# The end of an AdaLN and ternary feed-forward kernel, rebuilt: one quantisation for two tiles, weighing by GpSimd in halves, four swish buffers

## The diff under test

It acts on what follows the last attention unit. The two tiles of a quarter are weighed, measured and scaled in one operation each on VectorE (`end_quantise`), and both are rounded before the products of either begin. All copies `h_hi` of quarter b are ScalarE's and all `h_lo` VectorE's. GpSimd weighs all eight hidden halves (`end_weigh`), into buffers of their own. The swish has four buffers instead of two, and three pairs of PSUM banks take turns for the eight products. The turn of x2 goes ahead of `ffn2(a, 0)`, which waits for the low parts later. Both hidden tiles of b are rounded by VectorE, and the last quarter tile is kept by VectorE beside ScalarE. Statistics of the hidden rows are held apart for odd and even quarters, and a constant is folded into alpha once.

```diff
-        end_z_banks = (proj_bank, att_bank, proj_bank, wide_bank, att_bank, proj_bank, wide_bank, proj_bank)
+        end_z_banks = [(proj_bank, att_bank, wide_bank)[i % 3] for i in range(len(END_Z))]
         end_ffn1_bank = (att_bank[1], att_bank[0])
         end_half_bank = ((out_bank, wide_bank[0]), proj_bank)
+        end_turn_bank = wide_bank[1]
...
-                    if b == NQ - 2:
-                        pe.wait_ge(h_lo_dve, 2)
                     if b >= 1:
                         pe.wait_ge(hq_kept, 2 * b if b == NQ - 2 else 2 * b - 1)
                 tok = slice(t * P, (t + 1) * P)
+                lows = ((h_lo_made, (MT // 2) * (b + 1) - 2), (h_lo_dve, 2)) if b == NQ - 2 else (
+                    (h_lo_made, (MT // 2) * (b + 1)),)
                 three_pass(turn_bank[:, t * D:(t + 1) * D],
                            [(h_hi[:, m, tok], h_lo[:, m, tok], f2_hi[:, m, :], f2_lo[:, m, :])
                             for m in range(MT)],
-                           late=("lhsT", h_lo_made, (MT // 2) * (b + 1) - (2 if b == NQ - 2 else 0)) if t == 0 else None,
-                           ).then_inc(ffn2_mm, 1)
+                           late=("lhsT", *lows) if t == 0 else None).then_inc(ffn2_mm, 1)
...
-            ffn2(a, 0)
             for t in range(2):
                 end_x2_turn(b, t)
+            ffn2(a, 0)
             ffn2(a, 1)
             ffn1(b, range(MT), end_ffn1_bank, True)
             end_ffn2(b, 0)
...
             end_ffn2(b, 1)
             end_z(0)
             q_turn(a, 1, turn_bank, late_xg)
+            end_ffn2(b, 2)
             end_z(1)
-            end_ffn2(b, 2)
             end_z(2)
             end_ffn2(b, 3)
             end_z(3)
             keep_running(3, turn_bank)
             pe.wait_ge(xc_ready, NQ)
-            keep_running(2, turn_bank)
+            keep_running(5, turn_bank)
             q_turn(b, 0, out_bank)
+            q_turn(b, 1, turn_bank, alone=True)
             end_z(4)
             end_z(5)
-            q_turn(b, 1, out_bank)
             end_z(6)
             end_z(7)
...
-            hq_turn(a, 0, late_h[0])
+            end_hq_turn(0, turn_bank)
             keep_running(2)
+            end_hq_turn(1, end_turn_bank)
             end_last(0)
-            hq_turn(a, 1, late_h[1])
             half_turn(0, 0)
             half_turn(0, 1)
             end_last(1)
             for i in range(2):
+                half_turn(1, i)
+            for i in range(2):
                 half_product(0, i)
-            for i in range(2):
-                half_turn(1, i)
...
+            def end_quantise(b, xa, xg, between=None):
+                dve.wait_ge(xc_ready, b + 1)
+                n = steps.up(dve.tensor_tensor(xg, xa[:, :, :].unsqueeze(2).broadcast_to([P, 2, 2, D]),
+                                               g12_row[:, :, :].unsqueeze(1).broadcast_to([P, 2, 2, D]), ALU.mult))
+                ffn_after(n)
+                flat = [v[:, :, :].rearrange("p t i -> p (t i)") for v in (amax, qrec)]
+                n = steps.up(dve.tensor_reduce(flat[0], xg.rearrange("p t i d -> p (t i) d"), AX.X, ALU.max,
+                                               apply_absolute_value=True))
+                ffn_after(n)
+                n = steps.up(dve.reciprocal(flat[1], flat[0]))
+                per_tile = rms[:, :].unsqueeze(2).broadcast_to([P, 2, 2])
+                dve.wait_ge(rms_ready, 2 * b + 2)
+                ffn_after(n)
+                n = steps.up(dve.scalar_tensor_tensor(qscale[:, :, :], qrec[:, :, :], 127.0, per_tile, ALU.mult, ALU.min))
+                ffn_after(n)
+                for t in range(2):
+                    for i in range(2):
+                        dve.tensor_scalar(xg[:, t, i, :], xg[:, t, i, :], qscale[:, t, i:i + 1], ROUND, ALU.mult,
+                                          ALU.add).then_inc(q_rounded, 1)
+                    if t == 0 and between is not None:
+                        between()
+                n = steps.up(dve.tensor_tensor(qmax[:, :, :], amax[:, :, :], per_tile, ALU.mult))
+                dve.wait_ge(ln_done, 2)
+                ffn_after(n)
+                dve.scalar_tensor_tensor(deq[:, b % 2], qmax[:, :, :], 127.0,
+                                         alpha_q[:, 0:2].unsqueeze(1).broadcast_to([P, 2, 2]), ALU.max,
+                                         ALU.mult).then_inc(deq_made, 2)
+
+            def end_hidden(i, h):
+                b, t, c = END_Z[i]
+                dve.wait_ge(deq_made, 2 * b + t + 1)
+                dve.wait_ge(silu_done, 4 * (NQ - 2) + i + 1)
+                dve.scalar_tensor_tensor(h[t][:, c * MC:(c + 1) * MC], end_z_banks[i][1][:, :], deq[:, b % 2, t, 1:2],
+                                         late_swish[:, i % 4, :], ALU.mult, ALU.mult).then_inc(h_ready, 1)
...
-            n = quantise_weigh(a, 0, xa, late_xg)
-            ffn_after(n)
-            maximum = quantise_amax(0, late_xg)
-            h_high(b, 0)
-            n = quantise_weigh(a, 1, xa, late_xg)
-            h_low(b, 0)
-            quantise_round(a, 0, maximum, late_xg)
-            h_high(b, 1)
-            h_low(b, 1)
-            quantise_deq(a, 0)
-            ffn_after(n)
-            quantise_round(a, 1, quantise_amax(1, late_xg), late_xg)
-            quantise_deq(a, 1)
-            for i in range(3):
-                hidden(a, i // 2, i % 2, end_z_banks[i], late_h)
+            end_quantise(a, xa, late_xg[:, :, :, :], lambda: h_low(b, 0))
+            for j in range(1, MT // 2):
+                h_low(b, j)
+            for i in range(2):
+                end_hidden(i, late_h)
+            end_hidden(2, late_h)
             ffn_residual(b, out_bank, late_xa, gate1)
-            n = quantise_weigh(b, 0, late_xa)
-            ffn_after(n)
-            quantise_round(b, 0, quantise_amax(0))
-            quantise_deq(b, 0)
-            n = quantise_weigh(b, 1, late_xa)
-            hidden(a, 1, 1, end_z_banks[3], late_h)
-            ffn_after(n)
-            quantise_round(b, 1, quantise_amax(1))
-            quantise_deq(b, 1)
-            hidden(b, 0, 0, end_z_banks[4])
-            hidden(b, 0, 1, end_z_banks[5])
-            dve.wait_ge(h_weighted, 1)
-            n = hidden_max(0, late_h[0])
-            hidden(b, 1, 0, end_z_banks[6])
-            hidden(b, 1, 1, end_z_banks[7])
-            hidden_scales(a, 0, n).then_inc(hq_scaled, 1)
+            end_quantise(b, late_xa, xg)
+            end_hidden(3, late_h)
             dve.wait_ge(h_weighted, 2)
-            hidden_scales(a, 1, hidden_max(1, late_h[1])).then_inc(hq_scaled, 1)
-            for t in range(2):
-                hidden_deq(a, t)
+            hidden_scales(a, 0, hidden_max(a, 0, late_hw[0])).then_inc(hq_scaled, 1)
+            for i in range(4, 6):
+                end_hidden(i, h_tiles)
+            dve.wait_ge(h_weighted, 4)
+            n = hidden_max(a, 1, late_hw[1])
+            for i in range(6, 8):
+                end_hidden(i, h_tiles)
+            hidden_scales(a, 1, n).then_inc(hq_scaled, 1)
             half = [slice(i * MC, (i + 1) * MC) for i in range(2)]
             for t in range(2):
-                dve.wait_ge(h_ready, 4 * b + 2 * t + 2)
-                n = weigh(h_tiles[t][:, half[1]], g3_row[:, half[1]], late_weighted[:, t, half[1]])
-                dve.wait_ge(h_weighted, 3 + t)
-                ffn_after(n)
-                maximum = hidden_max(t, late_weighted[:, t, :])
-                if t == 0:
-                    dve.wait_ge(late_rounded, 1)
-                    hidden_scales(b, t, maximum).then_inc(hq_scaled, 1)
-                else:
-                    dve.wait_ge(late_rounded, 2)
-                    ffn_after(steps.up(hidden_scales(b, t, maximum)))
-                    for i in range(2):
-                        dve.tensor_scalar(late_weighted[:, t, half[i]], late_weighted[:, t, half[i]], hqscale[:, t:t + 1], ROUND,
-                                          ALU.mult, ALU.add).then_inc(hq_rounded, 1)
-                hidden_deq(b, t)
+                dve.wait_ge(h_weighted, 4 + 2 * (t + 1))
+                ffn_after(steps.up(hidden_scales(b, t, hidden_max(b, t, late_weighted[:, t, :]))))
+                for i in range(2):
+                    dve.tensor_scalar(late_weighted[:, t, half[i]], late_weighted[:, t, half[i]], hqscale[:, b % 2, t:t + 1],
+                                      ROUND, ALU.mult, ALU.add).then_inc(hq_rounded, 1)
+            flat = [v[:, :, :].rearrange("p q t -> p (q t)") for v in (hqmax, hamax, hrms, hdeq)]
+            n = steps.up(dve.tensor_tensor(flat[0], flat[1], flat[2], ALU.mult))
+            ffn_after(n)
+            dve.tensor_scalar(flat[3], flat[0], 127.0, alpha_q[:, 2:3], ALU.max, ALU.mult).then_inc(hdeq_made, 4)
+            dve.wait_ge(half_turned, 4)
+            dve.tensor_scalar(late_hqt[1][:, MT // 2:, :], end_half_bank[1][1][:, 0:D].bitcast(F16).rearrange(
```

(168 more changed lines are left out.)

26 lines of the change are left out of this document (9 added, 17 removed).

## What the kernel has to compute

```python
x1 = _ln(x) * (1.0 + scale1) + shift1
...
x = x + gate1 * attn_out
x2 = _ln(x) * (1.0 + scale2) + shift2
h = jax.nn.gelu(x2 @ ffn_w1 + ffn_b1, approximate=False)
x = x + gate2 * (h @ ffn_w2 + ffn_b2)
...
def _act_quant(x):
    scale = 127.0 / jnp.clip(jnp.max(jnp.abs(x), axis=-1, keepdims=True), 0.0001, None)
    y = jnp.clip(jnp.round(x * scale), -128, 127) / scale
...
def _linear_bit(x, w, g):
    xq = _act_quant(_rmsnorm(x, g))
    wq = _ternary_quant(w)
    return jnp.einsum('bsd,od->bso', xq, wq)
swish = jax.nn.silu(_linear_bit(x, w1, g1))
x_v = _linear_bit(x, w2, g2)
h = swish * x_v
return _linear_bit(h, w3, g3)
```

## Where the time went without the edit

| | before |
|---|---|
| device time, median of 3 (range) | 357.37 us (357.0 to 357.5) |
| the profiled execution: own time / span | 357.02 us / 355.2 us |
| PE busy | 333.2 us (94%) |
| PEld busy | 299.0 us (84%) |
| DVE busy | 223.8 us (63%) |
| ACT busy | 175.5 us (49%) |
| POOL busy | 130.4 us (37%) |

### Its profile

One profiled execution on the slowest core, in us unless ns is written; L12 is line 12 of the kernel. 1 busy time (PEld: TensorE's weight loads), 2 busy tenths in 40 slices (PEclk: granted clock), 3 DMA queues, 4 the chain that ended last, 5 costly groups with the idle time before them and its releaser, 6 DMA issues. The chain is left out here.

```text
span 355.2 us, 9806 instructions
## 1 busy us (share of the span) xinstructions
PE 333.2 (94%) x4181; PEld 299.0 (84%) x4181; DVE 223.8 (63%) x442; ACT 175.5 (49%) x343; POOL 130.4 (37%) x113
## 2 busy tenths in 40 slices
PE   8699999999999999999999999999999999998565
PEld 7689899899998989989889998789987898976253
DVE  3688846825859842532475076597566798596775
ACT  1133545554424554347137263767254766075484
POOL 2686304100923861646021430237121322261651
PEclk9899999999999999999999999999999999999789
DMA  7985920310054540100020010200102002000001
GB/s 247 339 256 167 307 102 2 119 33 2 2 182 118 175 150 5 63 31 2 2 62 3 0 31 2 62 2 0 61 2 61 2 3 62 30 2 0 0 2 59
DMA packets 20834, 24.41 MB, mean 69 GB/s; under 512 B 1780, under 2 KB 18328, under 8 KB 20792
## 3 DMA queue, kind: packets, MB, share of 16 engines
q1 hardware_dynamic: 20416, 23.50, 21.4%
q10 hardware_dynamic: 376, 0.30, 0.3%
HBM read 22.68 MB, written 1.11 MB: 67 GB/s over the span
## 5 line engine op out<-in xcount | busy, mean ns | idle before, releaser
L1541 ACT ACTIVATE q_t<-proj_banks,bias_cols 128x256 f32<-128x256 f32 x64 | 30.4, 476 | 67.7 <-PE proj_banks L546 67.6
L546 PE MATMUL proj_banks<-x_hi,w_hi 128*128 128x256 f32 x256 | 54.0, 293 | 2.8 <-DVE x_hi L1073 2.1
L546 PE MATMUL proj_banks<-x_lo,w_hi 128*128 128x256 f32 x256 | 52.4, 286 | 0.7 <-DVE x_lo L1081 0.7
L546 PE MATMUL proj_banks<-x_hi,w_lo 128*128 128x256 f32 x256 | 51.9, 284 | 0.0
L546 PEld LDWEIGHTS proj_banks<-x_hi,w_hi 128*128 128x128 f32 x256 | 40.6, 194 | 4.1 <-DVE x_hi L1073 2.3
L546 PEld LDWEIGHTS proj_banks<-x_lo,w_hi 128*128 128x128 f32 x256 | 40.5, 194 | 0.9 <-DVE x_lo L1081 0.9
L1144 DVE TENSOR_TENSOR v_sb<-proj_banks,bv_row 128x512 f32<-128x512 f32 x32 | 21.7, 684 | 29.8 <-PE wide_banks L624 29.8
L546 PEld LDWEIGHTS proj_banks<-x_hi,w_lo 128*128 128x128 f32 x256 | 40.3, 194 | 0.0
L624 PEld LDWEIGHTS att_banks<-probs_t,v_sb 32*128 32x128 f32 x512 | 29.8, 186 | 5.5 <-issue 5.4
L624 PE MATMUL att_banks<-probs_t,v_sb 32*128 32x32 f32 x512 | 31.6, 272 | 0.0
L1541 ACT ACTIVATE k_t<-proj_banks,bias_cols 128x256 f32<-128x256 f32 x64 | 30.1, 471 | 0.0
(11 more groups left out here) (273 smaller groups left out, 783.2 us busy)
## 6 DMA issues: line engine op xcount, KB each, us to landing
stage<-in_L_cond_qkv_w SPq DMA_DIRECT2D x16, 256.0 KB, 4.0
gate<-gate_rows_scratch SPq DMA_DIRECT2D x48, 64.0 KB, 2.4
stage<-in_L_cond_qkv_w SPq DMA_DIRECT2D x4, 512.0 KB, 4.2
stage<-in_L_cond_out_w SPq DMA_DIRECT2D x4, 512.0 KB, 4.2
work<-in_L_ffn_w SPq DMA_DIRECT2D x2, 1024.0 KB, 9.4
xin<-in_x SPq DMA_DIRECT2D x7, 256.0 KB, 2.9
bv_row<-in_L_cond_qkv_b SPq DMA_DIRECT2D x4, 256.0 KB, 5.0
work<-in_L_cond_ada_w SPq DMA_DIRECT2D x1, 1024.0 KB, 9.2
```

Source lines behind the costliest of these rows:

```text
L546: mm = pe.matmul(dst, l, r, start=start and i == 0, stop=stop and i == len(seq) - 1)
L1541: act.activation(dst[:, h, :], proj_bank[h % 2][:, s * QT:(s + 1) * QT], ACT.Identity, bias=bias_cols[:, c:c + 1]).then_inc(qk_kept, 1)
```

## On the chip

The kernel now needs 1.6% less time.

| | before | after |
|---|---|---|
| device time, median (range) | 357.19 us (356.05 to 357.5, 4 runs) | 351.17 us (350.24 to 352.6, 4 runs) |
| the profiled execution: own time / span | 357.02 / 355.2 us | 352.6 / 350.8 us |
| PE, DVE, ACT, POOL busy | 333.2, 223.8, 175.5, 130.4 us | 336.2, 218.7, 174.8, 129.1 us |

The ratio is 0.9841, with a 95% interval of 0.98 to 0.9881. The kernel is 6.0 us faster. The profiled execution after is the slowest of its four, so its stages show less gain than the median does.

What follows compares the result with a forecast made beforehand. No engine is full; a chain of small pieces between TensorE, VectorE, ScalarE and GpSimd sets the end. 1.0 + 0.8 + 2.4 - 1.3 + 3.4 = 6.3 us gives 351.1 us, stated as 351.3 us, range 348.3 to 354.8 us.

Steps and rivals of the forecast that it cites:

- the sum: All terms after the last attention unit together: 1.0 + 0.8 + 2.4 - 1.3 + 3.4 = 6.3 us saved.
- 1.0 us for the early turn and the sooner residual: Ahead of the last quarter's GELU product: x2's turn fills TensorE's 1.16 us wait, VectorE's residual isn't held up; 1.0 us saved.
- 0.8 us for roots that are ready sooner and fewer gaps between the next products: Products after the GELU product: both tiles' roots ready sooner, fewer TensorE gaps between products; 0.8 us saved.
- 2.4 us for the gap ahead of the seventh of the eight products with w1 and w2: Before the seventh product: the 2.22 us idle for the second tile's copy goes, both tiles being rounded first; 2.4 us saved.
- 1.3 us for the later start of the fifth: First product of b: starts later since one weighing and one maximum cover both tiles; 1.3 us given back.
- A tail of 9.2 us and 3.4 us saved: Last hidden half to last output: 12.6 us becomes 9.2 us, with VectorE spared scaling and its maximum sooner; 3.4 us saved.
- GpSimd's last weighing 3.5 us behind the last hidden half: Tail: GpSimd weighs every half at 1.27 us in one queue with the roots, its last about 3.5 us behind.
- 5.5 us from there to the last output: Tail after GpSimd's last weighing: maximum, scale, rounding, turn, copy and product add some 5.5 us.
- GpSimd's queue as what sets the tail: Tail: GpSimd's single queue of weighings and roots delays its last half about 3.5 us, within a 9.2 us tail.
- The way to a slower kernel, GpSimd and VectorE slowing each other: GpSimd's queue: eight weighings at twice 1.27 us add 10 us, only 6.3 us hidden; 361 us, chance of slower 0.07.

## Review

### Why the prediction was right

It said 351.3 us, and 351.17 us was measured, in place of 357.19 us. The direction and most steps held, but that the number came so near is partly luck. In the profiled execution (352.6 us) the tail gained 2.6 us less than the sum had, and the products before it gained 1.1 us more, so the stages gained 4.92 us and not 6.3 us. The median run was 1.4 us faster than this execution. It has no trace, so how its gain divides isn't known.

The main cause of the 6.0 us is that waits and work that stood in series at the end of the kernel now run side by side. Three parts were sized by putting each back. The largest is VectorE's list behind the last hidden half: put back to its old order and work, at full TensorE clock, it lengthened the tail (from the last hidden half to the last output) by 2.99 us (9.59 to 12.58) and the kernel from 349.34 to 353.16 us. The two tiles of the last quarter quantised and turned one after the other again, at full clock, cost 1.25 us (350.59 against 349.34 us). The turn of x2, put back behind the first half of the third quarter's second GELU product, brought back 1.15 us of TensorE's wait, and the last quarter's rows were complete 1.16 us later, in a stretch where the granted clock was 1.00 with and without it.

- **1.0 us for the early turn and the sooner residual: right.** The third quarter's rows were complete 1.20 us sooner. The wait of 1.16 us was gone from TensorE, and came back as 1.15 us with that part undone.
- **0.8 us for roots that are ready sooner and fewer gaps between the next products: about right**, with 0.65 us.
- **2.4 us for the gap ahead of the seventh of the eight products with w1 and w2, less 1.3 us for the later start of the fifth: right at full clock, too small in the profiled execution.** The gap was 2.22 us and not 2.4 before the change. At full clock, with the tiles together and not one after the other, the fifth product started 1.05 us later and the last hidden half followed it 2.09 us sooner: 1.04 us, where the sum had 1.1. The profiled execution gained 3.51 less 1.28 us there. The granted clock rose while the four products ran back to back (1.86, 1.19, 1.03 and 1.04 us), and before, with the gap between, they took 1.86, 1.62, 1.36 and 1.91 us. The sum had no term for the clock.
- **A tail of 9.2 us and 3.4 us saved: this is the step that failed.** In the profiled execution the tail took 11.49 us and saved 0.84 us. Its first term, GpSimd's last weighing 3.5 us behind the last hidden half, held: it ended 3.49 us after it (340.59 less 337.10 us). The second, 5.5 us from there to the last output, took 8.00 us. (The two terms add up to 9.0 us, not 9.2.) It had no term for TensorE's clock, which was granted at 1.00 in the tail before the change. After it the granted clock was 0.50 from 340 to 344 us and 0.55 from 344 to 346 us (0.50 of full speed is 1.2 GHz), and the first two of the four w3 products took 1.86 and 1.91 us in place of 1.03. The last two took 1.04 us. With more unread multiplications in TensorE's waits the clock stayed at full level, the tail took 9.59 us, and the kernel took 349.34 us. So at full clock the tail saves 2.7 us, and 1.9 of them were lost to the clock in the profiled execution.
- **GpSimd's queue as what sets the tail: right in time, too heavy in weight.** The longest chain went through ScalarE's squares and rounding, and then through TensorE's turns and products. Taking two weighings back from GpSimd left the profiled tail at 11.49 us, and its time (352.42 us, interval overlapping) doesn't decide. The order put back on VectorE holds a maximum of the third quarter (1.21 us), scales, four output scales and two weighings (0.6 to 0.7 us each) together; how the 2.99 us divide among them wasn't separated.
- **The way to a slower kernel, GpSimd and VectorE slowing each other: not for GpSimd's weighings.** They took 1.25 to 1.29 us each, not twice 1.27 us. VectorE was slowed: a pair of roundings took 1.64 us beside a weighing and 0.88 us without one. A weighing on VectorE, which reads two inputs, took 0.94 us beside a weighing on GpSimd and 0.68 us without one. The Trainium skill says in "GPSIMD Engine Reference", section "Key points", that GpSimd shares its SBUF interfaces with VectorE, with contention for VectorE instructions in a two-port mode or with two SBUF inputs. The 0.94 against 0.68 us agrees with it; the rounding reads one input, and no trace here shows whether it ran in a two-port mode.

What makes the clock fall in one execution and not in another stays open. In the profiled execution TensorE had waited 0.83, 1.05 and 0.78 us ahead of the fall, from 335.67 us on, with a short turn and unread multiplications between. With only the turn of x2 put back the waits in these places were 0.85, 1.05 and 1.01 us, and the clock stayed at 1.00 and the tail took 9.36 us.

The Trainium skill's page "TensorE: Matmul & The Clock Gate", Part 1, states that the throttled clock is the default and that activity releases it. The runs agree: the mean granted clock was 1.00 in all four runs with more unread multiplications, and 0.985 to 1.00 in the four of the changed kernel, the fastest (350.24 us) being the one at 1.00. That run is still 0.9 us slower than 349.34 us, so not all of the 1.8 us between the two medians is shown to be the clock.

Also open is whether GpSimd's two weighings bring anything by themselves at full clock (VectorE ends 0.6 us sooner with them), what the three pairs of banks, the four swish buffers and the new split of the high and low parts are worth, and how much the kernel before would gain from more unread multiplications, since its products of the last quarter ran at 0.50 to 0.70 too. None of these was tried.

### What to carry to other kernels

When a change takes waits out of a stage made of many small pieces, look at the granted clock of the stages behind it too: it can fall just where the new schedule needs it, and filling the waits with unread multiplications was worth 1.8 us here. Move work out of the list of the engine that carries the chain behind the last input, even where the total work stays the same; 3.0 us came from that, reordering and moved weighings together. Preparing two tiles together pays when the later start (1.05 us at full clock) is less than what the closed gap gives back (2.09 us).

### What the runs showed of the hardware

- The same kernel's runs can differ by TensorE's clock: 350.24 to 352.6 us without more multiplications, at mean clocks of 0.985 to 1.00, and 349.25 to 349.54 us with them, at a mean clock of 1.00 in each run. The mean clock doesn't explain it all, as two runs at 0.985 took 351.0 and 352.6 us.
- The same eight w3 matmuls (128x256) took 1.03 us at a granted clock of 1.00 and 1.86 us at 0.50. Four matmuls of 128x512 took 1.02 and 1.86 us.
- A weighing on GpSimd (128x512, f32) took 1.25 to 1.29 us whatever VectorE did, but two VectorE roundings of that size took 1.64 us beside it, and 0.88 us without it: one of the two took 1.24 us and the other 0.48 us.
- GpSimd can be slowed as well. Before the change its addition of 128x512 took 1.80 us and VectorE's weighing beside it 1.66 us; the next VectorE weighing, without GpSimd beside it, took 0.69 us. After the change the same addition (at 319.58 us) took 1.28 us; only one multiplication by the swish (0.75 us) ran on VectorE beside it. The two rows are from before:

```profile
309.81 1.80 POOL L1901 TENSOR_TENSOR late_xa<-late_xa,late_gb 128x512 f32<-128x512 f32 x1
310.50 1.66 DVE L1250 TENSOR_TENSOR late_xg<-xa,g_row 128x512 f32<-128x512 f32 x1
```
